# A two-chain convolution scan: TensorE released by an earlier reading, VectorE's operations in another order, transfers reordered

**Trace summary.** The page is one execution under the profiler, slowest core; times in us unless marked ns, Lnnn a source line. Parts: engine busy times, 40 slices in busy tenths (PEclk is TensorE's granted clock), DMA queues, the critical chain, the costliest instruction groups (busy, mean ns, idle before and its releaser), DMA issues.

```text
span 2212.7 us, 30679 instructions
## 1 busy us (share of the span) xinstructions
PE 2047.4 (93%) x10070; PEld 1704.7 (77%) x10070; DVE 1972.9 (89%) x3860; ACT 1324.6 (60%) x2316; POOL 553.2 (25%) x341
## 2 busy tenths in 40 slices
PE   1888899999998999999998999999999999999998
PEld 0777777787776777777777777778777777778887
DVE  6877889999997999999998899999999999998997
ACT  5668876456767676446667766546766544443343
POOL 0121222222222222222222222222222222222222
PEclk7999999999999999999999999999999999999999
DMA  9745644444555555335545655433564342332321
GB/s 349 257 154 185 219 157 132 160 149 141 180 197 184 190 197 182 123 112 200 179 162 195 212 178 170 149 106 129 178 217 156 112 156 90 112 112 86 116 90 68
DMA packets 218557, 356.46 MB, mean 161 GB/s; under 512 B 5280, under 2 KB 201888, under 8 KB 218400
## 3 DMA queue, kind: packets, MB, share of 16 engines
q1 hardware_dynamic: 218400, 354.51, 46.6%
HBM read 236.52 MB, written 117.96 MB: 160 GB/s over the span
## 4 chain that ended last, share of the span: by engine, by line
PE 56%; DVE 24%; ACT 9%; issue 7%; DMA 2%; DVEq 1%; POOL 0%; ACTq 0%; SPq 0%; POOLq 0%
PE y_ps L361 29%; PE one_ps L361 14%; PE minus_ps L361 13%; DVE z L689 10%; ACT positive L493 5%; DMA stat_in<-in_x 2%; DVE ends L716 2%; DVE e L699 2%; ACT xn L467 2%; DVE part L668 1%; DVE z L701 1%; DVE y_ps L677 1%; DVE e L713 1%; DVE y_ps L671 1%; DVE y_ps L673 1%
## 5 line engine op out<-in xcount | busy, mean ns | idle before, releaser
L351 POOL TENSOR_TENSOR xr<-positive,xr 128x800 f32<-128x800 f32 (+1 forms) x334 | 551.8, 1652 | 1653.3 <-DVE middle L705 1241.9
L361 PE MATMUL y_ps<-ends,w 128*128 128x264 f32 (+1 forms) x4008 | 813.7, 358 | 19.2 <-DVE y_ps L673 11.7
L361 PEld LDWEIGHTS y_ps<-ends,w 128*128 128x128 f32 x4008 | 680.3, 190 | 131.4 <-issue 14.8
L361 PE MATMUL y_ps<-e,w 128*128 128x272 f32 (+1 forms) x2004 | 466.9, 369 | 90.6 <-ACT positive L493 87.5
L361 PEld LDWEIGHTS y_ps<-e,w 128*128 128x128 f32 x2004 | 336.7, 190 | 195.4 <-DVE e L699 115.2
L491 ACT ACTIVATE positive<-y_ps 128x272 f32<-128x272 f32 (+1 forms) x334 | 164.3, 492 | 528.4 <-DVE z L689 511.6
L689 DVE SCALAR_TENSOR_TENSOR z<-y_ps,xn 128x864 f32<-128x864 f32 (+1 forms) x326 | 378.9, 1162 | 87.3 <-PE y_ps L361 72.9
L361 PE MATMUL one_ps<-middle,w 128*128 128x272 f32 (+1 forms) x2004 | 453.6, 362 | 0.0
L361 PE MATMUL minus_ps<-middle,w 128*128 128x272 f32 (+1 forms) x2004 | 452.2, 361 | 0.0
L467 ACT ACTIVATE xn<-xr,norm 128x300 f32<-128x300 f32 x764 | 428.8, 623 | 1.4 <-DVE norm L655 1.4
L361 PEld LDWEIGHTS one_ps<-middle,w 128*128 128x128 f32 x2004 | 347.2, 190 | 58.7 <-DVE middle L705 0.5
(11 more groups left out here) (59 smaller groups left out, 692.0 us busy)
## 6 DMA issues: line engine op xcount, KB each, us to landing
stat_in<-in_x SPq DMA_DIRECT2D x128, 900.0 KB, 7.2
xr<-in_x SPq DMA_DIRECT2D x96, 1200.0 KB, 8.6
out<-xr SPq DMA_DIRECT2D x96, 1200.0 KB, 5.9
xr<-in_taps SPq DMA_DIRECT2D x1, 576.0 KB, 10.2
bias_col<-in_bias SPq DMA_DIRECT2D x1, 0.5 KB, 11.2
```

The lines of the kernel that those rows point to most:

```text
L351: nc.gpsimd.tensor_tensor(x_row(c, n, lo, hi), positive[lane][:, lo:hi, :], x_row(c, n, lo, hi), ALU.add).then_inc(row_final[lane], 1)
L361: return nc.tensor.matmul(bank, weight, moving, start=start, stop=stop, skip_group_check=True)
```

**Old kernel.**

- time, median of 3 runs: 2214.79 us
- profiled execution: time / span: 2214.41 us / 2212.7 us
- PE (TensorE matmul) busy: 2047.4 us, 93%
- DVE (VectorE) busy: 1972.9 us, 89%
- ACT (ScalarE) busy: 1324.6 us, 60%
- POOL (GpSimd) busy: 553.2 us, 25%
- chain that ended last: PE 56%, DVE 24%, ACT 9%, issue 7%, DMA 2%
- mean granted TensorE clock: 0.986 of full speed

**Task.**

```python
# x: (64, 128, 36, 100) f32; kernel: (128, 9, 1, 128); bias: (128,)
def _gn(v, G=32, eps=1e-5):            # mean and variance over 4 channels and all of H, W
    g = v.reshape(B_, G, C_ // G, H_, W_)
    return ((g - m) / jnp.sqrt(s + eps)).reshape(v.shape)

def conv_ref(x, kernel, bias):         # a scan along H
    w = jnp.transpose(kernel[:, :, 0, :], (2, 0, 1))
    def step(carry, x_row):            # x_row: (64, 128, 100)
        inp = x_row + carry
        out = relu(conv1d(inp, w, pad=4) + bias[None, :, None])   # 9 taps, 128 to 128 channels
        return (out, out)
    ...
return x + conv_ref(_gn(x), L0_conv_kernel, L0_conv_bias)
```

**Change tried.** TensorE's wait ahead of a lane's first product is now for ScalarE's first reading (`plane0_read`) of the row before, and VectorE waits for the second ahead of its write to planes 1 and 2. `take_middle` and `end_streams` are cut into `outer_outputs`, `inner_outputs`, `last_difference` and `end_streams`, in one order for steps with two full rows and another for steps with halves. SyncE issues the half images of both chains ahead of a step's stores, which move to the step after; chain 1's first three chunks are loaded in steps 6, 9 and 12. In the prologue, six buffers take the first half images (two of them lie in chain 1's chunk buffers), part of the statistics' small operations stands ahead of the last half images, the first row's normalisation is shared otherwise between ScalarE and VectorE, and three large products instead of five stand ahead of step 0.

```diff
-    SLOTS = 4
+    SLOTS, FIRST_SLOTS = 4, 6
...
+        FIRST_NORM = ((0, 2), (4, 6))
...
+        def half_in(slot):
+            if slot < SLOTS:
+                return stat_in[:, slot, :]
+            first = HALF * (slot - SLOTS)
+            return xr[1][:, 0:XS - 1, :, :].rearrange("p s g n -> p (s g n)")[:, first:first + HALF]
...
@@ SyncE
-            load(1, 0)
-            load(1, 1)
+            FIRST_LOADS = (6, 9, 12)
             sp.wait_ge(weights_step, WEIGHT_STEPS)
-            load(1, 2)
-
+            for slot in range(SLOTS, FIRST_SLOTS):
+                sp.wait_ge(stat_taken[slot], uses[slot])
             for step in range(STEPS):
                 for c in CHAINS:
                     taken = taken_in(c, step)
...
-                    n = step - LEAD * c
-                    if 0 <= n < ROWS:
-                        k, part = divmod(n, R)
-                        if part == R - 2 and k >= 1 and k - 1 + XS < ALL_CHUNKS:
-                            load(c, k - 1 + XS)
-                        if part == R - 1:
-                            store(c, k)
-
+                for c in CHAINS:
+                    k, part = divmod(step - LEAD * c, R)
+                    if part == 0 and 0 < k <= ALL_CHUNKS:
+                        store(c, k - 1)
+                    if part == R - 2 and 0 < k <= ALL_CHUNKS - XS:
+                        load(c, k - 1 + XS)
+                if step in FIRST_LOADS:
+                    load(1, FIRST_LOADS.index(step))
+
+            store(1, ALL_CHUNKS - 1)
@@ TensorE
                 if step:
-                    pe.wait_ge(positive_ready[lane], step)
+                    pe.wait_ge(plane0_read[lane], step)
                 blocks_of(y_ps[lane][:, 0, :], 3, e[lane][:, 1, :], slice(lo, hi), 0, U)
...
-            stay_warm(5)
+            stay_warm(3)
@@ ScalarE
                 nc.scalar.activation(positive[lane][:, lo:hi, 0:W:M],
-                                     by_image(y_ps[lane][:, 0, 0:S])[:, lo:hi, 0:U], ACT.Relu)
+                                     by_image(y_ps[lane][:, 0, 0:S])[:, lo:hi, 0:U],
+                                     ACT.Relu).then_inc(plane0_read[lane], 1)
...
-            normalise(0, 0, 0, HELP)
+            act.wait_ge(x_loaded[0][0], 16)
+            act.wait_ge(stats_step[0], STAT_STEPS)
+            for first, end in FIRST_NORM:
+                normalise(0, 0, first, end).then_inc(first_norm_ready, 1)
@@ VectorE
-            def take_middle(lane, step):
+            def outer_outputs(lane, step):
...
                 dve.wait_ge(part_ready[lane], 2 * step + 1)
+                if step:
+                    dve.wait_ge(positive_ready[lane], step)
                 nc.vector.scalar_tensor_tensor(y_1[:, :, 0:U - 1], two[:, :, 0:U - 1], 4.0, t1[:, :, 0:U - 1],
                                                ALU.mult, ALU.add)
                 nc.vector.tensor_tensor(y_2[:, :, 0:U - 1], t1[:, :, 1:U], two[:, :, 1:U],
                                         ALU.add).then_inc(y02_ready[lane], 1)
+
+            def inner_outputs(lane, step):
+                _, _, lo, hi = work(lane, step)
+                two = by_image(y_ps[lane][:, 0, 0:S])[:, lo:hi, 0:U]
                 dve.wait_ge(part_ready[lane], 2 * step + 2)
                 dve.wait_ge(y02_ready[lane], step + 1)
-                nc.vector.scalar_tensor_tensor(two, two, 2.0, t2, ALU.mult, ALU.add).then_inc(y1_ready[lane], 1)
+                nc.vector.scalar_tensor_tensor(two, two, 2.0, part[lane][:, 1, lo:hi, :], ALU.mult,
+                                               ALU.add).then_inc(y1_ready[lane], 1)
...
+            def last_difference(lane, step):
+                _, _, lo, hi = work(lane, step)
+                nc.vector.tensor_tensor(e[lane][:, 2, K * lo:K * hi], plane(lane, D[2], lo, hi),
+                                        plane(lane, D[4], lo, hi), ALU.subtract).then_inc(e2_ready[lane], 1)
+
             def end_streams(lane, step):
                 _, _, lo, hi = work(lane, step)
                 at = slice(K * lo, K * hi)
-                nc.vector.tensor_tensor(e[lane][:, 2, at], plane(lane, D[2], lo, hi), plane(lane, D[4], lo, hi),
-                                        ALU.subtract).then_inc(e2_ready[lane], 1)
                 dve.wait_ge(e2_ready[lane], step + 1)
...
             for step in range(STEPS):
-                take_middle(0, step)
-                for lane in LANES:
-                    end_streams(lane, step)
-                take_middle(1, step)
+                if LEAD <= step < ROWS:
+                    outer_outputs(0, step)
+                    last_difference(0, step)
+                    inner_outputs(0, step)
+                    last_difference(1, step)
+                    end_streams(0, step)
+                    end_streams(1, step)
+                    outer_outputs(1, step)
+                    inner_outputs(1, step)
+                else:
+                    last_difference(0, step)
+                    last_difference(1, step)
+                    end_streams(0, step)
+                    end_streams(1, step)
+                    outer_outputs(0, step)
+                    inner_outputs(0, step)
+                    outer_outputs(1, step)
+                    inner_outputs(1, step)
```

More of the change, by code:

```diff
@@ L156, in conv_scan_kernel @@
         x_stored = [[sem(f"x_stored{c}_{s}") for s in range(XS)] for c in CHAINS]
-        stat_loaded = [sem(f"stat_loaded{s}") for s in range(SLOTS)]
-        stat_taken = [sem(f"stat_taken{s}") for s in range(SLOTS)]
+        stat_loaded = [sem(f"stat_loaded{s}") for s in range(FIRST_SLOTS)]
+        stat_taken = [sem(f"stat_taken{s}") for s in range(FIRST_SLOTS)]
         sum_taken = sem("sum_taken")
@@ L177, in conv_scan_kernel @@
         ends_ready = per_lane(sem, "ends_ready")
+        plane0_read = per_lane(sem, "plane0_read")
         positive_ready = per_lane(sem, "positive_ready")
@@ L181, in conv_scan_kernel @@
         first_normalised = sem("first_normalised")
+        first_norm_ready = sem("first_norm_ready")
         base_taken = per_chain(sem, "base_taken")
@@ L224, in image_rows @@
                     xn[c][:, k % NS, :, ROW * b:ROW * b + W])
-        HELP = 4
+        FIRST_NORM = ((0, 2), (4, 6))
         half_slot, half_use = {}, {}
-        uses = [0] * SLOTS
+        uses = [0] * FIRST_SLOTS
+        def half_in(slot):
[3 more added lines that the diff above has]
+            return xr[1][:, 0:XS - 1, :, :].rearrange("p s g n -> p (s g n)")[:, first:first + HALF]
         def place_half(c, g, j, slot):
@@ L241, in conv_scan_kernel @@
                 for j in range(2 * G):
-                    place_half(c, g, j, 2 * c + j % 2 if c or g else j % SLOTS)
+                    place_half(c, g, j, 2 * c + j % 2 if c or g else j % FIRST_SLOTS)
         def summed(c, g):
@@ L262, in load_half @@
                 sp.dma_start(
-                    stat_in[:, slot, :],
+                    half_in(slot),
                     x_view[:, first_image(c, g) + b, half * HALF:(half + 1) * HALF],
@@ L288, in store @@
                 ).then_inc(x_stored[c][k % XS], 16)
-            for j in range(SLOTS):
+            for j in range(FIRST_SLOTS):
                 load_half(0, 0, j)
@@ L293, in _ @@
             sp.dma_start(bias_col[:, :], bias.rearrange("(c one) -> c one", one=1)).then_inc(weights_loaded, 16)
-            for j in range(SLOTS, 2 * G - 2):
+            for j in range(FIRST_SLOTS, 2 * G - 2):
                 load_half(0, 0, j)
@@ L458, in normalise @@
                 g = k // CHUNKS
-                if first == 0:
+                if first == 0 and (c or k):
                     act.wait_ge(x_loaded[c][k % XS], 16 * (k // XS + 1))
@@ L469, in normalise @@
                                                 bias=norm[c][:, g % 2, 1, b:b + 1])
-                if end == G or (c == 0 and k == 0):
+                if end == G:
                     last.then_inc(norm_ready[c], 1)
+                return last
             def take_one(lane, step):
@@ L507, in take_sum @@
                 if half == 0:
-                    nc.scalar.activation(minus_base[c][:, b:b + 1], stat_in[:, slot, 0:1], ACT.Copy,
+                    nc.scalar.activation(minus_base[c][:, b:b + 1], half_in(slot)[:, 0:1], ACT.Copy,
                                          scale=-1.0).then_inc(base_taken[c], 1)
@@ L512, in take_sum @@
                     act.wait_ge(sum_taken, len(taken))
-                nc.scalar.activation(unused[:, 0, :], stat_in[:, slot, :], ACT.Identity,
+                nc.scalar.activation(unused[:, 0, :], half_in(slot), ACT.Identity,
                                      bias=minus_base[c][:, b:b + 1],
@@ L521, in take_square_sum @@
                     act.wait_ge(stat_taken[taken[-1][0]], taken[-1][1] + 1)
-                nc.scalar.activation(unused[:, 1, :], stat_in[:, slot, :], ACT.Square,
+                nc.scalar.activation(unused[:, 1, :], half_in(slot), ACT.Square,
```

(38 more changed lines are left out.)

**Effect.** About level: a run takes 0.25% more time than it did.

The changed kernel takes 2220.16 us (median of 10 runs, 2217.92 to 2222.46), the kernel before 2215.19 us beside it. The ratio is 1.0025, with a 95% interval of 1.0016 to 1.0034: slightly slower, where 2131 us was forecast.

The account below looks back on a forecast made before the run. TensorE was taken to set the pace in the 121 full steps, VectorE in the 46 half steps. Gains of 45 + 25 + 9 + 5 = 84 us gave 2131 us, range 2098 to 2172.

Parts of the forecast that it names:

- TensorE's gap goes when it waits for the first reading only: Full steps: TensorE runs through once its wait moves to ScalarE's first reading; 45 us taken from 61 us of idle time.
- VectorE follows, with 13.5 us of work in a step of 14.1 us, and spacing its operations takes 0.4 us out: Full steps: VectorE keeps up with TensorE, spacing dependent operations to save about 0.4 us per step; part of the 45 us.
- Two bubbles less make half steps 0.2 us shorter: The 46 half steps at both ends, set by VectorE: two bubbles less, about 0.2 us each, 9 us.
- Half images ahead of stores are worth 25 us: First 23 steps: issuing half images ahead of stores ends ScalarE's waits and TensorE's slow clock; 21 plus 4 us.
- the 21 forecast: Before the double statistics: pairs of steps of 11.9 and 11.1 us become 8.0 each; 7 us, three times, 21 us.
- The 4 us added for later steps: Later steps with half images queued behind stores: another 4 us from issuing the half images first.
- The prologue gives 5 us: Prologue: six slots instead of four start transfers without a pause, and less stands behind the last half image; 5 us.
- The way to the other side: 46 half steps: lane 0's later outer outputs idle TensorE, its clock falls; 143 us lost, 2274 us; slower given 0.03.

**Why the prediction was wrong.**

"Full steps" are the 121 in which both lanes work on eight images; "half steps" are the 23 at each end of the run in which each lane has four.

**The main cause.** The new order of VectorE's operations costs 83 us, which eats a gain of 77 us from the rest of the change: with VectorE's old order alone put back, the changed kernel takes 2137.5 us instead of 2220.2. The order puts VectorE operations that read two SBUF operands into the time of GpSimd's add, and they are held until the add is over. In a full step lane 0's difference grows from 0.45 to 1.06 us; in a half step the two end streams take 1.66 us, against 0.90 with the add cut short and 0.82 with it moved away. With the add cut to a tenth and VectorE's order left as changed, full steps fall from 14.08 to 13.66 us, half steps from 9.10 to 8.35 us, and the kernel takes 2138.4 us. With the whole add moved behind the end streams, the usual full step takes 13.68 us and a half step 8.27 us, so it is the add's place and not its size that counts. In the kernel before, GpSimd's first add ran while VectorE worked on PSUM operands (the operations that make `part` and `y_ps`), and the difference was issued just as the add ended, at 1007.93 + 1.89 = 1009.82:

```profile
1007.93 1.89 POOL L351 TENSOR_TENSOR xr<-positive,xr 128x800 f32<-128x800 f32 x1 [7.76 <-DVE middle L705]
...
1009.50 0.45 DVE L677 SCALAR_TENSOR_TENSOR y_ps<-y_ps,part 128x272 f32<-128x272 f32 x1
1009.86 0.45 DVE L713 TENSOR_TENSOR e<-z 128x288 f32<-128x288 f32 x1
```

The prediction took no account of this arrangement.

The Trainium skill ("SBUF — State Buffer", section "Who interferes with whom") says that a VectorE instruction with two SBUF inputs contends with a GpSimd instruction that reads SBUF, while one with at most one SBUF input and outside the two-port modes does not. The traces agree on both halves: during GpSimd's adds an operation of eight elements per partition on two SBUF operands took 1.76 us (0.17 us outside them), and one with a PSUM operand 0.16 us; `part` of 128x272, with one PSUM operand, took 0.43 us during an add and outside.

**"TensorE's gap goes when it waits for the first reading only": right.** With this wait alone changed in the kernel before, a full step went from 14.15 to 13.66 us and the time from 2214.7 to 2159.8 us; 45 us had been forecast for the full steps, 51.4 were measured. The gap was a true wait: in the chain of the kernel before, each full step went from TensorE's end products through VectorE's `z` to ScalarE's two readings and back to TensorE. One reading of the timeline was off without effect: the first reading ended 0.73 us before the second (1002.59 and 1003.32), not 0.9 us.

**"VectorE follows, with 13.5 us of work in a step of 14.1 us, and spacing its operations takes 0.4 us out": the step that failed.** It priced the order as if VectorE's operations kept their lengths in any place. (By its busy time VectorE had 12.9 us of work in a step, 545.6 of 600 us; 13.5 us holds the bubbles too.) The bubbles went, but lane 0's difference was held by about 0.6 us, and lane 1's difference now stands ahead of the end streams. TensorE became ready 0.5 us earlier per step and then waited for VectorE's end streams, and the full steps kept 8.2 us of the 51.4. Even without the collision the spacing brings nothing: with the short add, full steps took 13.66 us, as with the old order. The 0.4 us did come out of VectorE's step, but TensorE was busy for 593.7 of 600 us, and VectorE only waited longer for its end products (0.76 us against 0.33).

**"Two bubbles less make half steps 0.2 us shorter": failed, with the wrong sign.** They are 1.1 us longer (9.10 against 8.03 us), 25.3 us in the last 23 and about 15 us in the first 23. About 0.8 us of that is the collision: 0.75 us went with the short add, 0.83 us with the add moved behind the end streams. The other 0.3 to 0.4 us is the order itself (8.27 and 8.35 us in these two runs against 7.99 us with the old order): lane 0's `part`, the first operation of its outputs, stands behind both end streams, TensorE may not overwrite the `minus` products' bank before it, and VectorE then waits for lane 1's `minus` product.

**"Half images ahead of stores are worth 25 us": right cause, too large.** In the kernel before, this reordering alone gave 17.2 us in the first 23 steps of its profiled execution, the fastest of four, and 13.6 us (8.9 to 16.2) in the median time. The three stalls went and the clock stayed at 1.00 of full speed where its mean had been 0.83, 18.6 us in the first 14 steps. That is 2.4 us less than the 21 forecast, because a pair of such steps fell to 8.0 and 8.7 to 8.9 us and not to twice 8.0. The 4 us added for later steps were not there: the three steps with two half images took 13.6, 11.5 and 12.0 us (12.2, 11.5 and 12.0 before).

**"The prologue gives 5 us": right in size.** It ends after 52.8 to 54.3 us in the five kernels that have the change and after 59.7 to 60.6 us in the three that don't; its several parts were not tried one by one.

**The way to the other side.** The rival was that lane 0's outputs, now behind both end streams in the half steps, make TensorE idle until its clock falls, at 3.1 us a step. Its first half is there, and is the smaller part of the loss. Its price is not: from 2020 to 2217 us, in nearly all of the last half steps of the changed kernel, the granted clock was 1.00 of full speed, and the loss was 1.1 us a step. The larger part, the held operations, was not among the rivals.

**What to carry to other kernels.**

Before VectorE's operations are put in another order, note for each whether it reads two SBUF operands, and look in the timeline at what GpSimd does in its new place: an operation of 0.17 us took 1.76 us there. When a wait of the bounding engine is taken away, check in the chain that the next engine in the loop has that much room, and time that part alone: here one wait was worth 51 us and arrived together with an order that cost 83. Cut the time into stages, with the step length of each: here a total of +0.25% was made of terms from 4 to 25 us with both signs, and behind the 8 us of the full steps stood a gain of 52 and a loss of 44.

**What the runs showed of the hardware that was not expected.**

- The hold lasts until GpSimd's instruction ends, however small the held operation is: eight elements per partition waited 1.6 us, and lane 0's difference ended 0.31 to 0.32 us after the add in every full step in which it began during it.
- GpSimd's add is itself somewhat longer when it begins amid such operations: 1.18 us in a half step of the changed kernel, 1.03 us with VectorE's old order; with the short add, 0.43 us against 0.27 us for the second add of the same step. GpSimd's spans are rough, so this is less sure than the rest.
